# ScalarE's order in the last loop of a four-layer GNN kernel: source rows a step later, turned x3 first

**Profile.** How to read it: one execution, slowest core, us unless ns; L and a number is a source line. 1 busy time by engine, 2 the same in 40 slices (tenths; PEclk the granted TensorE clock), 3 DMA queues, 4 the chain that set the end, 5 groups by cost and what they waited for, 6 DMA issues and landing times. The chain is left out here.

```text
span 2163.5 us, 24571 instructions
## 1 busy us (share of the span) xinstructions
PE 1853.0 (86%) x5525; PEld 953.6 (44%) x5525; DVE 1442.2 (67%) x2642; ACT 1157.3 (53%) x2376; POOL 916.6 (42%) x1049
## 2 busy tenths in 40 slices
PE   5999999599999999999999995952881878888885
PEld 2444444244444444444444443521781444444442
DVE  5365555077777777777777774327985687788774
ACT  1344434255555555555555552224884888778772
POOL 2212102156666666666666663444553222232214
PEclk9999999799999999999999998975555887787777
DMA  7752102534444444444444445554556877777743
GB/s 251 246 206 67 25 10 31 141 133 171 171 164 164 158 164 171 171 167 161 167 156 171 171 147 199 98 93 156 113 111 189 244 223 222 223 221 215 225 133 119
DMA packets 165550, 344.68 MB, mean 159 GB/s; under 512 B 30146, under 2 KB 30627, under 8 KB 164966
## 3 DMA queue, kind: packets, MB, share of 16 engines
q1 hardware_dynamic: 130710, 247.28, 32.6%
q0 software_dynamic: 31424, 92.08, 19.0%
q10 hardware_dynamic: 3344, 4.51, 0.7%
HBM read 171.91 MB, written 153.71 MB: 151 GB/s over the span
## 5 line engine op out<-in xcount | busy, mean ns | idle before, releaser
L687 PE MATMUL d_p_h<-w3a,d_xT 128*128 128x512 f32 x632 | 286.4, 596 | 23.1 <-DMA d_xT<-in_xT 23.1
L687 PE MATMUL d_p_o<-d_w,d_uT 128*128 128x512 f32 x632 | 284.5, 593 | 3.0 <-ACT d_uT L762 3.0
L687 PE MATMUL d_p_p<-d_wr,d_x1T 128*128 128x512 f32 x632 | 285.1, 594 | 0.0
L562 POOL TENSOR_SCALAR d_small<-d_mv 128x1 f32<-128x1 f32 x158 | 78.0, 494 | 297.5 <-DVE d_mv L813 149.5
L851 DVE TENSOR_TENSOR d_zz<-d_yg,d_xbeta 128x512 f32<-128x512 f32 x79 | 136.9, 1733 | 96.2 <-POOL d_yg L902 96.2
L687 PEld LDWEIGHTS d_p_h<-w3a,d_xT 128*128 128x128 f32 x632 | 120.9, 192 | 176.0 <-issue 176.0
L687 PEld LDWEIGHTS d_p_o<-d_w,d_uT 128*128 128x128 f32 x632 | 119.8, 190 | 153.8 <-issue 149.2
L755 ACT ACTIVATE d_yn<-d_y,d_small 128x512 f32<-128x512 f32 x79 | 64.3, 814 | 228.4 <-POOL d_small L567 228.4
L1739 PE MATMUL f_p_qv<-filters,same_dst 128*128 128x512 f32 x160 | 126.4, 962 | 66.8 <-ACT same_dst L1819 66.8
L687 PEld LDWEIGHTS d_p_p<-d_wr,d_x1T 128*128 128x128 f32 x632 | 114.5, 191 | 114.4 <-issue 114.4
L783 ACT ACTIVATE d_x<-d_zz,d_small 128x512 f32<-128x512 f32 x79 | 64.2, 813 | 176.6 <-POOL d_small L567 176.6
(11 more groups left out here) (285 smaller groups left out, 4110.3 us busy)
## 6 DMA issues: line engine op xcount, KB each, us to landing
sum_counted<-m_tile_sum SPq DMA_DIRECT2D x10, 2112.0 KB, 7.8
state<-d_empty SPq DMA_DIRECT2D x80, 264.0 KB, 2.4
update<-d_empty SPq DMA_DIRECT2D x80, 256.0 KB, 2.3
pair_x<-x SPq DMA_DIRECT2D x40, 512.0 KB, 4.2
out_rows<-pair_rows SPq DMA_DIRECT2D x40, 512.0 KB, 3.7
d_xT<-in_xT SPq DMA_DIRECT2D x79, 256.0 KB, 2.7
d_z<-sum_counted SPq DMA_DIRECT2D x79, 256.0 KB, 2.8
d_x<-in_x SPq DMA_DIRECT2D x79, 256.0 KB, 3.1
```

Of the source, the lines that this page charges most:

```text
L562: nc.gpsimd.tensor_scalar(tmp, var, factor, add, ALU.mult, ALU.add).then_inc(done, 1)
L687: last = nc.tensor.matmul(out[:, :], lhsT[:, c, :], w[:, c, :], start=(c == 0), stop=(c == KB - 1))
```

**Starting point.**

- time, median of 3 runs: 2165.41 us (2161.45 to 2167.32)
- the profiled execution: 2165.3 us, span 2163.5 us
- PE busy: 1853.0 us (86%)
- DVE busy: 1442.2 us (67%)
- ACT busy: 1157.3 us (53%)
- idle of PE before the queries (L1739, same_dst), until ACT L1819: 66.8 us in 20 steps

**Computes.**

```python
qkv = x @ W
q, k, v = jnp.split(qkv, [Fqk, 2 * Fqk], axis=-1)      # 512 each, 8 heads of 64
qs, ks, vs = (q * scaling)[src], k[dest], v[dest]
aw = jnp.einsum('ehf,ehf->eh', qs, ks)
m = jax.ops.segment_max(aw, src, num_segments=n)
e = jnp.exp(aw - m[src])
denom = jax.ops.segment_sum(e, src, num_segments=n)
alpha = e / denom[src]
out = jax.ops.segment_sum(alpha[:, :, None] * vs, src, num_segments=n)
...
x = _layernorm(x + _L3_gnn_ref(...), axis=-1)
```

**Modification.** Only ScalarE's order within a step of the phase changes. The two copies of turned x3 come ahead of away_from. source_rows leaves its place behind x3_rows and comes behind second_product_out, for the tile of one step earlier (e - 1), so that a tile's source rows are normalised one step later. The loop of ScalarE has one step more than the others' already.

```diff
                 late = HERE[step - 1] if step else 0
-                if 0 <= d < T:
-                    away_from(d)
                 if 0 <= c < T:
                     x3_turned_out(c, 0)
                     x3_turned_out(c, 1)
+                if 0 <= d < T:
+                    away_from(d)
                 if 0 <= e < T:
                     state_factors(e)
                 if 0 <= b < T:
@@ -1918,6 +1918,8 @@
                     scores_out(d)
                 if 0 <= b < T:
                     second_product_out(b)
+                if 0 <= e - 1 < T:
+                    source_rows(e - 1)
                 for u in range(unit + early, unit + early + between):
                     tile_normalise(nc, k, act, u)
                 if a < T:
@@ -1928,8 +1930,6 @@
                     x3_squares(b, 0)
                     x3_squares(b, 1)
                     x3_rows(b)
-                if 0 <= e < T:
-                    source_rows(e)
                 for u in range(unit + early + between, unit + TILES[step]):
                     tile_normalise(nc, k, act, u)
```

**Effect.** Slower: a run takes 1.5% more time than it did.

The changed kernel takes 2192.32 us, median of 3 runs (2190.03 to 2194.71), against 2165.41 us before. The ratio is 1.015, with a 95% interval of 1.01 to 1.02: 27 us slower. The profiled span is 2190.5 us, 27.0 us more than before.

The account below looks back on a forecast made before the run. No engine was taken as full: each 23.9 us step is bound by a chain through three engines. Some 16 steps at 0.6 us give 10 us, the last steps 3 us: 2165.4 - 13 = 2152 us, range 2137 to 2172.

Parts of the forecast that it names:

- ScalarE no longer stands for o_neg, and the queries start some 3.5 us earlier, at the high clock: Loop step: ScalarE's 2.28 us stand goes, queries start some 3.5 us earlier and keep the fast clock, against 6.68 us before.
- Most of that is off the path: Loop step: ScalarE next stops at state_factors for VectorE's f_fall; new cycle 23.3 us, 0.6 us less per step.
- Source rows behind the second product do no harm: ScalarE behind second_product_out: source rows' 1.6 us meet about 0.9 us of waiting; 2.28 us fall away, x3_rows in time.
- The spread product and the values take 7.4 us, as before: TensorE, end of the loop's cycle: 7.4 us for the spread product and values, within the 23.3 us step.
- Against the low clock spoke a late step: Evidence against slower values: after 1.74 us idle, spread product and values took 2.29 and 5.07 us, no more than in loop.
- The other side: Values' matmuls all at 1.2 GHz, 6.7 us not 5.3: step 0.8 us longer, 2178 us; slower given 0.17.
- Some 3 us from the last steps: Last steps, without tiles: query_out follows the queries directly; 3 us gained from earlier and faster queries.

**Why the prediction was wrong.**

The prediction was 2152 us, 13 us faster; measured were 2192.32 us, 27 us slower and outside its range.

**The main cause.** The change makes the product of the queries early, but the product that spreads the scalars waits for ScalarE's copies of the queries and the scores. Those come behind the factors for the node's state, which wait for VectorE's f_fall, and behind two node tiles. So TensorE's idle time, 3.6 us ahead of the queries, became 4.8 us ahead of that spread product. The granted clock was 0.50 (1.2 GHz) when TensorE began again, and the spread product took 3.78 us instead of 2.05, the values behind it 6.71 and 5.58 us in turn instead of 5.3. These two lie on the path from step to step: in the changed kernel the steps with values of 6.7 us took some 26.1 us, those with 5.6 us some 25.0 us. The queries, which gained 3 us (6.68 to 3.70), are not on it. On average a step grew from 23.81 to 25.63 us. Shown by filling: with 4 us of useless matmuls put into the gap, and everything else as in the change, the spread product took 2.05 us again and the kernel 2145.31 us, against 2166.05 us for the kernel before beside it (ratio 0.9917, interval 0.9889 to 0.9945); a step took 22.65 us. Shown from the other side: with the queries merely held back until VectorE's product of the scores, so that the gap lies ahead of them again, the kernel took 2142.56 us, against 2159.85 us before (ratio 0.9933, interval 0.9904 to 0.9963).

The Trainium skill, in "TensorE: Matmul & The Clock Gate", section "HAM oscillation — how this bites in real kernels", describes a loop whose waits, there for transfers, lower the clock anew in every iteration, each of which then starts cold. This trace agrees, with a granted clock of 0.50 in each of the 16 spread products that follow the 4.8 us gap.

Point by point:

- *ScalarE no longer stands for o_neg, and the queries start some 3.5 us earlier, at the high clock.* Right. They start 1.29 us after the transposes begin, where it was 4.91 us, and take 3.70 us.
- *Most of that is off the path; ScalarE stops at the factors for the state, and only the 0.66 us that its copy of the queries waited for them is gained, so that a step would take 23.3 us.* Right for ScalarE. It stood 3.63 us for f_fall, and from the factors to the copy of the queries it went from 6.03 us (1950.62 to 1956.65) to 5.27 us (1969.39 to 1974.66). With the gap filled, the steps in which the spread product and the values took as long as before the change (2.05 and 5.4 us) were 23.1 to 23.3 us long.
- *Source rows behind the second product do no harm.* Right. The copy of turned x3 still had 1.78 us of waiting for the transposes, and with the same order and the wait on the queries added the kernel took 2142.56 us, less than the 2159.85 us before the change. The move costs by the gap that it makes, and not by what ScalarE does at its new place.
- *The spread product and the values take 7.4 us, as before.* This step failed: the low clock that the gap ahead of them leaves was put into the sum at nothing. From the start of the spread product to VectorE's use of the values it was 7.37 us before (1957.44 to 1964.81), and 10.45 us (1949.28 to 1959.73) and 9.33 us (1975.44 to 1984.77) in two steps after. That is 2.5 us more on average, less the 0.7 us gained on ScalarE: 1.8 us a step.
- *Against the low clock spoke a late step in which, after 1.74 us of idling, the two took 2.29 and 5.07 us.* The wrong witness: the gap that the change makes is 4.80 us. Its length could have been estimated from the trace before: ScalarE starts to copy the turned ssp out at 1950.74, after which the four small matmuls of the second product need about 1 us, and the spread product was forecast 0.8 us after 1955.99, which leaves about 5 us, as an estimate.
- *The other side was named, the values wholly at 1.2 GHz, with 2178 us.* The right mechanism, undersized: 0.8 us a step instead of 1.8. The spread product's own 1.7 us at the low clock was left out; the 1.4 us for the values was more than the 0.8 us that they lost on average.
- *Some 3 us from the last steps.* The step without tiles did gain 2.6 us (21.86 to 19.26); the start and the end of the phase lost 2.3 us.

Of the two parts of the change, the move of source rows alone took 2191.39 us (2159.85 before beside it), the copies of x3 ahead of away_from alone 2151.58 us. So the loss is that of the first, and the second alone gains: ratio 0.9956, interval 0.9929 to 0.9982.

**What to carry to other kernels.**

When a wait on TensorE is taken away but the loop is closed elsewhere, the idle time may only move, as here: work out where it goes and how long it is there, and reprice every matmul behind it at the clock that such a gap leaves in the same trace. A gap is cheapest ahead of a product that isn't on the path. Two short tests tell this from a plain scheduling loss: hold the early product back with a wait, and fill the gap with matmuls that nothing reads, no longer than the gap and only in the steps that have it.

**What had not been expected of the hardware.**

- The small matmuls of the product that spreads the scalars, of 8 rows and 128 columns, also slow down with the clock: the eight of a step, recorded as 16, took 2.05 us at 1.00 and 3.78 us at 0.50.
- A matmul of 256 float32 columns is recorded as two, and costs about 0.45 us at the high clock: 9 took 4.05 us, 18 took 7.94 us.
- The clock can fall in the midst of work. With 9 such matmuls put into the gap ahead of the spread product, TensorE stood only 0.92 us between them and the spread product and then worked without a break. The granted clock was 1.00 in both, and yet it was 0.66 in the microsecond from 1971.00 on and 0.50 in the next; its mean over the values was 0.67. In 10 of 16 steps the values took 5.4 us, not 3.70. With 18 such matmuls, which left no gap ahead of the spread product, the values took 3.70 us in every step of the loop. What makes the difference is open.
- The values' 5.3 us of the kernel before are of the same kind: the clock rises in the queries' last microsecond and falls again in the values, though from 1949.93 on TensorE stood only 0.28 us. By stretches (span, busy time of PE, PEld, DVE, ACT and POOL, granted clock, DMA share, GB/s):

```profile
1954.02:1955.52 1.50, 1.50 (x3) 0.65 (x2) 1.32 (x2) 1.37 (x6) 0.00 (x0) 0.50 0.99 311
1955.52:1957.02 1.50, 1.50 (x7) 0.64 (x6) 0.00 (x0) 0.84 (x2) 1.07 (x2) 0.85 0.63 249
1957.02:1958.52 1.50, 1.22 (x11) 1.08 (x10) 0.83 (x3) 1.47 (x6) 0.88 (x1) 1.00 1.03 292
1958.52:1960.02 1.50, 1.50 (x10) 1.28 (x9) 1.14 (x4) 1.40 (x5) 0.00 (x0) 0.78 1.09 202
1960.02:1961.52 1.50, 1.50 (x3) 0.57 (x2) 1.47 (x2) 1.21 (x4) 0.00 (x0) 0.50 1.00 232
```

- The kernel before itself spread widely: 2144.73 to 2169.81 us over 19 runs on one chip. The mean granted clock of the whole execution goes with it: 0.904 and 0.906 in the two shortest, 0.885 to 0.887 in the three longest. The trace read here is of one execution of 2165.3 us, with 0.891; whether the shorter ones have the high clock in more of the values' products was not profiled.
